# Attention plus mixture-of-experts block on 8 cores: gates transposed one step sooner and stored by ScalarE, first gate row loaded ahead of the spreads, bias part ahead of the odd head's split on GpSimd

## The chip, the cores and the metric

The kernel runs on the 8 cores of one Trainium2 chip, each core on its own half of one of four batches (every second token), with no communication. The metric is the device time in microseconds of the slowest core; lower is better.

## The reference, cut to what matters

```
x: (4, 1024, 128);  xn = layernorm(x)
attn = causal softmax attention, 16 heads of 64, of xn, @ w_u + b_u
ffn(xn):                                  # residual + gated experts
  z      = layernorm(xn) * gamma + beta
  probs  = softmax(z @ Wr + br); scores, idx = top_k(probs, 2)
  full_e = relu(z @ W1_e + b1_e) @ W2_e + b2_e          # e = 0..7
  c_e    = relu(b1_e) @ W2_e + b2_e;  c_total = sum_e c_e
  out    = xn + sum over the 2 selected e of score_e * (full_e - c_e + c_total)
return x + attn + ffn
```

## The kernel before, in words

A core handles 512 query tokens and 1024 keys. The main loop has 8 iterations `it` (a pair of heads and one expert each) of 8 steps `u`; a step is one unit, that is one block of 128 queries of one head. Every engine runs its own list in order, and semaphores join them. In a step TensorE (PE) computes the `scores` of the unit three ahead, the `transposes` of the probabilities of the current unit, and then the step's jobs from `aux_jobs`: hidden blocks `h` of the expert, `pv` (the function `weighted`, probabilities times values, of one head), projections `qk` of the pair after next, values `v`, the expert's output `y_first` and `y_second`. VectorE (DVE) takes row maxima (`row_max`, L766), the low parts of all splits (L752, L777) and the gated sum `add_expert` (L792, L794); ScalarE (ACT) the exponentials (L608), the high parts (L590, L619) and staging copies. Matrices are multiplied as a high and a low part, which is why everything is split.

Four PSUM banks are a ring. `ring_items` lists their users in the order of PE's jobs; a user takes the next bank and waits (`bank_is_read`) until the user four places before it has been read out (`freed`): a transposed chunk `t` by its `pT_lo` on DVE, a hidden block by its relu on ACT. The sequence around the gates in iteration 0 is: t6, t7 (unit 4), h3, t8 (unit 5), gates, qk6.

GpSimd (POOL) splits weights and the projections q and k (`split_qk`, L499 and L501), splits a normalized head output (`split_head`, L507 to L511, after DVE's `o_n`, L785) and adds the experts' bias part `add_bias_part` (L481 four times, L486 once) into `csum`. `split_qk(6)`, the first of pair 2, waits until both spreads of pair 1 have landed.

The SP queue issues most DMAs, in a written order, each behind the waits of those before it. `spread(pair, h)` (L349) copies the split q and k of a pair to the other half of the partitions with four DMAs: q_zd from q_hi, q_zd from q_lo, k_c from k_lo, k_c from k_hi. It waits until the pair's `split_qk` are done (`qk_lo`); `scores` of a head wait for it (`qk_in`). Ahead of `spread(it + 1, 1)` SP also waits for `ld_r`, the landing of the row of reciprocals `r_bc` of head 2 it, which ACT loads (L638). The gates (36 x 128) are transposed on PE (L1110), copied to `gateT` by ACT (L669), stored to DRAM by SP (L395), and each expert's row is loaded back as a broadcast over 128 partitions (`load_gates`, L336, into the two halves of `g_bc`). In iteration 0 the order on SP is: spread(1, 0), w1, wait for `ld_r`, spread(1, 1), store of the gates, `load_gates(0)`, `load_gates(1)`, then wqk and w2 of the next iteration. `add_expert(0)` waits for `load_gates(0)`.

Of the kernel before, what the change touches and what calls it, by code (L numbers as in the profile page):

```python
# [18 lines left out]
ACT = mybir.ActivationFunctionType  # L19
# [3 lines left out]
P = 128  # L23
# [13 lines left out]
def build(nc, x, later, params, w_qk, w_v, w_u, w_1, w_2, out):  # L37
# [17 lines left out]
    with ExitStack() as ctx:  # L55
# [134 lines left out]
        def aux_jobs(it, u):  # L190

            hidden, v = [("h", FB * it + f) for f in range(FB)], 4 + 2 * it
            if it == PAIRS - 1:
                return [hidden[0:2], [("pv", 2 * it - 1)], hidden[2:4], [("y_first", it), ("out", it - 1)],
                        [("y_second", it)], [("pv", 2 * it)], [], [("c_total", 0)]][u]
            more_v = v < 4 * GROUPS
            more_qk = [("qk", 3 * (it + 2) + k) for k in range(3)] if it + 2 < PAIRS else [None] * 3
            jobs = [([] if it else [("qk", 5)]) + hidden[0:1],
                    [("pv", 2 * it - 1)] if it else [],
                    hidden[1:2] + ([("v", v)] if more_v else []),  # L200
                    hidden[2:3],
                    hidden[3:4],
                    [("pv", 2 * it)] + ([] if it else [("gates", 0)]) + more_qk[0:1],
                    ([("out", it - 1)] if it else []) + ([("v", v + 1)] if more_v else []) + more_qk[1:2] + [("y_first", it)],
                    [("y_second", it)] + more_qk[2:3]][u]
            return [job for job in jobs if job]
# [94 lines left out]
        def _(sp):  # L301
# [10 lines left out]
            def load_wv(group):  # L312
                if group:
                    sp.wait_ge(wv_lo_done, group)
                sp.dma_start(wv_raw[:, :], w_v[group]).then_inc(ld_wv, 16)
# [17 lines left out]
            def load_gates(e):  # L333
                if e >= 2:
                    sp.wait_ge(acc_step, acc_no("y", e - 2))
                sp.dma_start(g_bc[:, e % 2, :], gate_rows[e:e + 1, :].to_broadcast([P, NQ])).then_inc(ld_g[e % 2], 16)  # L336
# [37 lines left out]
            for it in range(PAIRS):  # L374
                nxt = it + 1 < PAIRS
                if it + 2 < PAIRS:
                    load_wqk(it + 2)
                if it:
                    load_w2(it)
                if nxt:  # L380
                    spread(it + 1, 0)
                if it:
                    load_wu(it)
                if nxt:
                    load_w1(it + 1)
                if it % 2 and it // 2 + 2 < GROUPS:
                    load_wv(it // 2 + 2)
                if nxt:
                    sp.wait_ge(ld_r, 16 * (2 * it + 1))
                    spread(it + 1, 1)  # L390
                if it:
                    load_gates(it + 1)
                if it == 0:
                    sp.wait_ge(gT_sb, 1)
                    sp.dma_start(gate_dram, gateT[0:(NX + 1) * QB, :]).then_inc(gT_out, 16)  # L395
                    sp.wait_ge(gT_out, 16)
                    load_gates(0)
                    load_gates(1)
            sp.wait_ge(t_ready, chunk_no(UNITS - QB + 1))
            for i in range(2):  # L400
                sp.dma_start(res[HD * i:HD * (i + 1), :, :], x_t[0:HD, i::2, :]).then_inc(ld_res, 16)
# [6 lines left out]
        def _(pool):  # L408
# [58 lines left out]
            def split_w2(e):  # L467
                pool.wait_ge(ld_w2, 16 * (e + 1))
                if e:
                    pool.wait_ge(y_ready, e)  # L470
                nc.gpsimd.tensor_scalar(w2_hi[:, :], w2_raw[:, :], 1.0, 1.0, ALU.mult, ALU.mult).then_inc(w2_hi_done, 1)
                pool.wait_ge(w2_hi_done, e + 1)
                nc.gpsimd.tensor_tensor(w2_lo[:, :], w2_raw[:, :], w2_hi[:, :].bitcast(F32), ALU.subtract
                                        ).then_inc(w2_lo_done, 1)

            def add_bias_part(e):

                pool.wait_ge(w2_lo_done, e + 1)
                for f in range(FB):
                    c = w2_raw[:, P * f:P * (f + 1)]  # L480
                    nc.gpsimd.tensor_scalar(c, c, rb1[:, FB * e + f:FB * e + f + 1], 1.0, ALU.mult, ALU.mult).then_inc(c_scaled, 1)  # L481
                pool.wait_ge(c_scaled, FB * (e + 1))
                if e:
                    pool.wait_ge(c_added, e)
                v = csum[:, :, :].rearrange("p f h -> p (f h)")
                nc.gpsimd.tensor_tensor(v, v, w2_raw[:, :], ALU.add).then_inc(c_added, 1)  # L486
# [51 lines left out]
            for it in range(PAIRS):  # L538
                nxt = it + 1 < PAIRS
                if it == 0:  # L540
                    split_qk(4)
                    split_qk(5)
                split_w2(it)
                if it:
                    split_head(2 * it - 1)
                add_bias_part(it)
                if it + 2 < PAIRS:
                    split_wqk(it + 2)
                if nxt:
                    split_w1(it + 1)  # L550
                    split_head(2 * it)
                    split_wu(it)
                if it % 2 and it // 2 + 2 < GROUPS:
                    split_wv(it // 2 + 2)
                if it + 2 < PAIRS:
                    for k in range(3):
                        split_qk(3 * (it + 2) + k)

        @block.scalar
        def _(act):  # L560
# [97 lines left out]
            for it in range(PAIRS):  # L658
                nxt = it + 1 < PAIRS
                for u in range(STEPS):  # L660
                    unit = STEPS * it + u
                    transposed_hi(unit)
                    if slot_of(unit) == 2 and unit // QB < HEADS - 1:
                        store_recip(unit // QB)
                    for n in put_off(it, u - 1):
                        hidden_hi(n)
                    if ("gates", 0) in aux_jobs(it, u):
                        act.wait_ge(gT_ready, 1)
                        nc.scalar.activation(gateT[0:(NX + 1) * QB, :], ps[0:(NX + 1) * QB, ring_bank("gates", 0), 0:P], ACT.Copy  # L669
                                             ).then_inc(gT_sb, 1)  # L670
                    if unit + AHEAD < UNITS:
                        exponent(unit + AHEAD)
                    for kind, n in aux_jobs(it, u):
                        if kind == "qk":
                            stage_qk(n)
                        if kind == "v":
                            value_hi(n)
                        if kind == "h" and n not in put_off(it, u):
                            hidden_hi(n)
                    if unit % QB == 3 and unit < UNITS - 1:  # L680
                        load_recip(unit // QB)

# [513 lines left out]
```

## Time and profile before

| | |
|---|---|
| time, median of 2 runs | 231.08 us (229.98 and 232.18) |
| profiled execution: time / span of slowest core | 229.85 us / 228.1 us (core 6) |
| spans of the 8 cores | 224.1 to 228.1 us |
| PE busy | 213.2 us, 94% |
| DVE / ACT / POOL busy | 184.3 / 170.6 / 170.6 us |
| granted TensorE clock | 0.995 to 1.000 on the cores |

The time of an execution is 1.75 us more than the span of its slowest core. An iteration takes about 25 us; iteration 0 runs from about 26 to 47 us, iteration 1 to about 72 us. In the rows below the first two numbers of a timeline row are start and duration in us; a bracket gives the idle time of the engine before it and what ended it, and "issue" means that nothing the profile shows ended it.

### The profile page before, as it was taken

How to read it: one execution, taken by the hardware profiler on the slowest of the kernel's cores; microseconds unless marked ns; L12 is line 12 of the kernel's file. 1: busy time of each engine (PE TensorE's matmuls, PEld its weight loads, DVE VectorE, ACT ScalarE, POOL GpSimd, SP SyncE). 2: the span in 40 equal slices, each digit the busy share in tenths (PEclk: the TensorE clock that was granted, in tenths of full speed). 3: DMA queues.
4: the chain of work that ended last, by engine and by line, in shares of the span. 5: the costliest groups of instructions: out<-in, count | busy, mean ns of one | idle time of the engine just before them, and what ended most of it. 6: DMA issues, size and time to landing. Idle time of an engine off the chain costs nothing.

```text
span 228.1 us, 4094 instructions; the slowest of 8 cores (224.1 to 228.1 us)
## 1 busy us (share of the span) xinstructions
PE 213.2 (94%) x1249; PEld 181.1 (79%) x1249; DVE 184.3 (81%) x385; ACT 170.6 (75%) x359; POOL 170.6 (75%) x227
## 2 busy tenths in 40 slices
PE   7799889987999999999999999999999998999993
PEld 6587678866787897889897897789887887788893
DVE  2888799929886988969885988878796978898973
ACT  2577999845995789848986799758986887689621
POOL 6469695683997999799878999799979996545400
PEclk9999999999999999999999999999999999999999
DMA  5368084849638347653839255844756193940401
GB/s 141 94 176 171 2 160 96 164 94 214 156 82 203 87 85 195 124 153 83 212 94 213 72 116 163 164 134 92 172 133 163 46 184 102 202 162 0 95 0 46
DMA packets 17261, 28.78 MB, mean 126 GB/s; under 512 B 2296, under 2 KB 7128, under 8 KB 17240
## 3 DMA queue, kind: packets, MB, share of 16 engines
q1 hardware_dynamic: 14688, 24.44, 46.4%
q10 hardware_dynamic: 2552, 4.10, 6.9%
q8 instruction: 10, 0.16, 0.3%
q14 instruction: 11, 0.09, 0.1%
HBM read 14.05 MB, written 0.31 MB: 63 GB/s over the span
## 4 chain that ended last, share of the span: by engine, by line
PE 46%; DVE 18%; ACT 17%; issue 10%; DMA 5%; SPq 1%; ACTq 1%; DVEq 0%
PE ps L975 9%; PE ps L1018 8%; PE ps L988 7%; PE ps L929 7%; PE ps L931 6%; PE ps L930 6%; DVE pT_lo L777 5%; DVE hid_lo L752 4%; ACT prb L608 4%; DVE prb L766 4%; ACT pT_hi L619 3%; ACT h_st L584 3%; DMA r_bc<-recip_rows 2%; ACT hid_hi L590 2%; DMA gate_rows<-gateT 2%
## 5 line engine op out<-in xcount | busy, mean ns | idle before, releaser
L766 DVE CUSTOM_DVE_ANT_0 prb<-ps,mask 128x1024 f32<-128x1024 f32 (+1 forms) x64 | 52.2, 817 | 18.6 <-PE ps L975 18.1
L619 ACT ACTIVATE pT_hi<-ps 128x256 fp32r<-128x256 f32 (+1 forms) x96 | 47.5, 514 | 21.8 <-PE ps L988 21.7
L608 ACT ACTIVATE prb<-prb,nmax 128x1024 f32<-128x1024 f32 (+1 forms) x64 | 53.0, 829 | 13.4 <-DVE nmax L766 12.1
L777 DVE TENSOR_TENSOR pT_lo<-ps,pT_hi 128x256 fp32r<-128x256 f32 (+1 forms) x96 | 54.1, 592 | 6.6 <-ACT pT_hi L619 5.5
L988 PE MATMUL ps<-ident,prb 128*128 128x128 f32 x320 | 47.8, 274 | 1.2 <-DVE vv L758 1.1
L988 PEld LDWEIGHTS ps<-ident,prb 128*128 128x128 f32 x320 | 38.0, 141 | 7.7 <-DVE vv L758 1.6
L1018 PE MATMUL ps<-pT_hi,vv 128*128 128x512 f32 (+7 forms) x128 | 37.7, 314 | 1.5 <-DVE g_bc L792 1.5
L1018 PE MATMUL ps<-pT_lo,vv 128*128 128x512 f32 (+7 forms) x128 | 35.5, 314 | 0.0
L975 PE MATMUL ps<-k_hi,q_zd 128*128 128x256 f32 (+1 forms) x96 | 30.1, 367 | 0.5 <-DVE nmax L766 0.5
L752 DVE SCALAR_TENSOR_TENSOR hid_lo<-h_st,rb,hid_hi 128x512 fp32r<-128x512 f32 x32 | 29.7, 933 | 0.0
L975 PE MATMUL ps<-k_c,q_zd 128*128 128x256 f32 (+1 forms) x96 | 29.0, 357 | 0.0
L1018 PEld LDWEIGHTS ps<-pT_hi,vv 128*128 128x128 f32 x128 | 24.2, 189 | 2.7 <-issue 1.7
L1018 PEld LDWEIGHTS ps<-pT_lo,vv 128*128 128x128 f32 x128 | 24.3, 190 | 1.0
L590 ACT ACTIVATE hid_hi<-h_st,rb_neg 128x512 fp32r<-128x512 f32 x32 | 23.2, 725 | 1.0
L507 POOL TENSOR_SCALAR o<-o_n 128x512 fp32r<-128x512 f32 x14 | 8.7, 618 | 18.7 <-DVE o_n L785 15.9
L584 ACT ACTIVATE h_st<-ps,par 128x512 f32<-128x512 f32 x32 | 21.7, 678 | 0.0
L975 PEld LDWEIGHTS ps<-k_hi,q_zd 128*128 128x128 f32 x96 | 17.3, 188 | 4.9 <-DVE nmax L766 0.9
L975 PEld LDWEIGHTS ps<-k_c,q_zd 128*128 128x128 f32 x96 | 16.9, 188 | 3.2
L511 POOL TENSOR_TENSOR o<-o_n,o 64x512 fp32r<-64x512 f32 x14 | 18.0, 1285 | 1.2
L501 POOL TENSOR_TENSOR k_lo<-qk_st,k_hi 128x512 fp32r<-128x512 f32 x13 | 16.8, 1291 | 1.1
L602 ACT ACTIVATE qk_st<-ps 128x512 f32<-128x512 f32 x20 | 11.8, 590 | 5.0 <-PE ps L931 5.0
L929 PE MATMUL ps<-x2T_hi,w_hi 128*128 128x512 f32 x32 | 15.2, 476 | 0.1
(142 smaller groups left out, 469.8 us busy)
## 6 DMA issues: line engine op xcount, KB each, us to landing
w_raw<-w SPq DMA_DIRECT2D x16, 256.0 KB, 4.6
q_zd<-q_hi SPq DMA_DIRECT2D x15, 256.0 KB, 3.2
k_c<-k_lo SPq DMA_DIRECT2D x15, 256.0 KB, 3.9
k_c<-k_hi SPq DMA_DIRECT2D x15, 256.0 KB, 4.6
r_bc<-recip_rows ACTq DMA_DIRECT2D x15, 256.0 KB, 3.6
g_bc<-gate_rows SPq DMA_DIRECT2D x9, 256.0 KB, 5.6
q_zd<-q_lo SPq DMA_DIRECT2D x16, 128.0 KB, 3.2
wqk_raw<-w_qk SPq DMA_DIRECT2D x8, 128.0 KB, 5.0
```

What stands on the lines that cost most here:

```text
L511: nc.gpsimd.tensor_tensor(o_2[0:HD, head % 2, :], o_n[0:HD, :], o_1[0:HD, head % 2, :].bitcast(F32), ALU.subtract).then_inc(o_lo, 1)
L584: nc.scalar.activation(st, ps[:, ring_bank("h", n), :], ACT.Relu, bias=par[:, B1 + n:B1 + n + 1]).then_inc(h_relu, 1)
L590: nc.scalar.activation(hid_hi[:, n % FB, :], st, ACT.Identity, bias=rb1_neg[:, n:n + 1]).then_inc(h_hi, 1)
L608: nc.scalar.activation(v, v, ACT.Exp, bias=nmax[:, m], scale=-1.0, accum_out=rsum[:, head % 4, slot:slot + 1]).then_inc(exp_done, 1)
L619: nc.scalar.activation(pT_view(pT_hi[head % 2], unit, c), chunk_view(unit, c), ACT.Copy).then_inc(t_hi, 1)
L752: nc.vector.scalar_tensor_tensor(out=hid_lo[:, n % FB, :], in0=h_st[:, n % 2, :], scalar=rb1[:, n:n + 1], in1=hid_hi[:, n % FB, :].bitcast ...
L766: nc.vector.tensor_tensor_reduce(prb[slot_of(unit)][:, :], score_view(unit), mask[:, NK - n:NK], 1.0, MASKED, ALU.add, ALU.min, nmax[:, m] ...
L777: nc.vector.tensor_tensor(pT_view(pT_lo[head % 2], unit, c), chunk_view(unit, c), pT_view(pT_hi[head % 2], unit, c).bitcast(F32), ALU.subt ...
L929: pe.matmul(dst, w_hi, m_hi, start=start, stop=False)
L975: mm = pe.matmul(ps[:, b if slot >= 2 else 2, 0:nk], q_zd[h][:, part, q], keys[:, k0:k0 + nk], start=(part == 0), stop=(part == 1))
L988: mm = pe.transpose(ps[:, ring_bank("t", n), P * k:P * (k + 1)], prb[slot_of(unit)][:, P * (k0 + k):P * (k0 + k + 1)], ident[:, :])
L1018: mm = pe.matmul(ps[:, head_bank(head), q0:512], vv[head // GH % 2][:, kb, head % GH, :], pT[:, src], start=(kb == 0 and part == 0), stop= ...
```

## The change

Three edits. GpSimd: `add_bias_part(it)` runs before `split_head(2 * it - 1)` and not after it. Gates: the job moves from step 5 (behind `pv`) to step 4 (behind h3) of iteration 0; ACT copies them after the step's exponential and hidden block, then waits for its own copy and issues the store itself. SP: the store is gone from its list; it waits for the store's landing and loads gate row 0 ahead of the wait for `ld_r` and of spread(1, 1); row 1 is loaded behind that spread as before.

```
@@ aux_jobs
-                    hidden[3:4],
-                    [("pv", 2 * it)] + ([] if it else [("gates", 0)]) + more_qk[0:1],
+                    hidden[3:4] + ([] if it else [("gates", 0)]),
+                    [("pv", 2 * it)] + more_qk[0:1],
@@ block.sync
+                if it == 0:
+                    sp.wait_ge(gT_out, 16)
+                    load_gates(0)
                 if nxt:
                     sp.wait_ge(ld_r, 16 * (2 * it + 1))
                     spread(it + 1, 1)
-                if it:
-                    load_gates(it + 1)
-                if it == 0:
-                    sp.wait_ge(gT_sb, 1)
-                    sp.dma_start(gate_dram, gateT[0:(NX + 1) * QB, :]).then_inc(gT_out, 16)
-                    sp.wait_ge(gT_out, 16)
-                    load_gates(0)
-                    load_gates(1)
+                load_gates(it + 1)
@@ block.gpsimd
                 split_w2(it)
+                add_bias_part(it)
                 if it:
                     split_head(2 * it - 1)
-                add_bias_part(it)
@@ block.scalar (was ahead of the exponential of the step; now in its job loop)
-                    if ("gates", 0) in aux_jobs(it, u):
-                        act.wait_ge(gT_ready, 1)
-                        nc.scalar.activation(gateT[...], ps[...], ACT.Copy).then_inc(gT_sb, 1)
+                        if kind == "gates":
+                            act.wait_ge(gT_ready, 1)
+                            nc.scalar.activation(gateT[...], ps[...], ACT.Copy).then_inc(gT_sb, 1)
+                            act.wait_ge(gT_sb, 1)
+                            nc.scalar.dma_start(gate_dram, gateT[0:(NX + 1) * QB, :]).then_inc(gT_out, 16)
```

## Rows read from the trace of the kernel before

**Rows 1.** Spans of three of the cores.
```profile
core 0: 224.1 us, clock 1.000
...
core 3: 226.5 us, clock 0.995
...
core 6: 228.1 us, clock 0.999
```

**Rows 2.** Timeline of DVE, first gated product, cores 0, 3 and 6.
```profile
47.88 0.69 DVE L792 TENSOR_TENSOR g_bc<-ps,g_bc 128x512 f32<-128x512 f32 x1 [1.94 <-issue]
...
50.32 0.69 DVE L792 TENSOR_TENSOR g_bc<-ps,g_bc 128x512 f32<-128x512 f32 x1 [2.62 <-issue]
...
50.95 0.69 DVE L792 TENSOR_TENSOR g_bc<-ps,g_bc 128x512 f32<-128x512 f32 x1 [4.15 <-issue]
```

**Rows 3.** Chain that ended last, core 6: start, us, what.
```profile
35.05 4.55 DMA r_bc<-recip_rows
...
42.39 3.82 DMA gate_rows<-gateT
```

**Rows 4.** Timeline of ACT, cores 0, 6 (two rows) and 3.
```profile
38.21 0.26 ACT L669 ACTIVATE gateT<-ps 36x128 f32<-36x128 f32 x1
...
39.04 0.26 ACT L669 ACTIVATE gateT<-ps 36x128 f32<-36x128 f32 x1
39.74 1.15 ACT L608 ACTIVATE prb<-prb,nmax 128x1024 f32<-128x1024 f32 x1 [0.44 <-DVE nmax L766]
...
39.97 0.26 ACT L669 ACTIVATE gateT<-ps 36x128 f32<-36x128 f32 x1
```

**Rows 5.** DMA issues, us to landing: spread(1, 1) on cores 6, 3; end.
```profile
k_c<-k_hi SPq DMA_DIRECT2D x1, 256.0 KB, 5.0
...
k_c<-k_hi SPq DMA_DIRECT2D x1, 256.0 KB, 4.4
...
out<-prb ACTq DMA_DIRECT2D x1, 128.0 KB, 1.9
```

**Rows 6.** Source L336, core 6, 28 to 66 us: its two loads.
```profile
DMA to landing us min/median/max: 4.6/5.5/6.4
```

**Rows 7.** Windows, core 6: last numbers are DMA share and GB/s.
```profile
42.00:44.00 2.00, 2.00 (x11) 1.60 (x10) 2.00 (x3) 1.91 (x6) 1.83 (x3) 1.00 1.03 205
```

**Rows 8.** Timeline of POOL, core 6, split_qk(6).
```profile
46.80 0.62 POOL L499 TENSOR_SCALAR k_hi<-qk_st 128x512 fp32r<-128x512 f32 x1 [0.54 <-DMA k_c<-k_hi]
```

**Rows 9.** Timeline of SP, core 6: gate rows, spread(2, 0) first and last.
```profile
46.23 0.82 SPq L336 DMA_DIRECT2D g_bc<-gate_rows  x2
...
52.70 0.62 SPq L349 DMA_DIRECT2D q_zd<-q_hi  x1
...
54.83 0.63 SPq L349 DMA_DIRECT2D k_c<-k_hi  x1
```

**Rows 10.** Timeline of PE, first scores of pair 2, cores 0, 3, 6.
```profile
60.21 0.63 PE L975 MATMUL ps<-k_hi,q_zd 128*128 128x512 f32 x2
...
61.55 0.62 PE L975 MATMUL ps<-k_hi,q_zd 128*128 128x512 f32 x2
...
63.02 0.62 PE L975 MATMUL ps<-k_hi,q_zd 128*128 128x512 f32 x2
```

**Rows 11.** Timelines, core 6: DVE's pT_lo of unit 4; PE's transposes(5).
```profile
36.62 1.28 DVE L777 TENSOR_TENSOR pT_lo<-ps,pT_hi 128x512 fp32r<-128x512 f32 x2
...
36.15 0.38 PE L988 MATMUL ps<-ident,prb 128*128 128x128 f32 x2
```

**Rows 12.** Timelines, core 6: POOL's bias part and next even head; PE's project_out(0).
```profile
61.18 1.88 POOL L481 TENSOR_SCALAR w_raw<-w_raw,rb 128x128 f32<-128x128 f32 x4
63.14 1.28 POOL L486 TENSOR_TENSOR csum<-csum,w_raw 128x512 f32<-128x512 f32 x1
...
69.82 0.62 POOL L507 TENSOR_SCALAR o<-o_n 128x512 fp32r<-128x512 f32 x1 [1.24 <-DVE o_n L785]
...
68.42 0.48 PE L1028 MATMUL ps<-o,wu 128*128 128x512 f32 x1
```

More of the change, by code:

```diff
@@ L666, in _ @@
                         hidden_hi(n)
-                    if ("gates", 0) in aux_jobs(it, u):
-                        act.wait_ge(gT_ready, 1)
-                        nc.scalar.activation(gateT[0:(NX + 1) * QB, :], ps[0:(NX + 1) * QB, ring_bank("gates", 0), 0:P], ACT.Copy
-                                             ).then_inc(gT_sb, 1)
                     if unit + AHEAD < UNITS:
@@ L679, in _ @@
                             hidden_hi(n)
+                        if kind == "gates":
+                            act.wait_ge(gT_ready, 1)
+                            nc.scalar.activation(gateT[0:(NX + 1) * QB, :], ps[0:(NX + 1) * QB, ring_bank("gates", 0), 0:P],
+                                                 ACT.Copy).then_inc(gT_sb, 1)
+                            act.wait_ge(gT_sb, 1)
+                            nc.scalar.dma_start(gate_dram, gateT[0:(NX + 1) * QB, :]).then_inc(gT_out, 16)
                     if unit % QB == 3 and unit < UNITS - 1:
```

## The prediction

> **What bounds the kernel now.** I read the spans of the cores first, then the chain that ended last, then the timelines of the engines and of SP around the place where the chain leaves the engines. PE is busy 94% of the span, and from iteration 2 on the chain is PE's own work with short waits; there an iteration has nothing to lose to this change but what it adds. The exception is iteration 0. There the chain goes through DMAs: the row of reciprocals lands at 35.05 + 4.55 = 39.6 us, only then SP issues spread(1, 1), behind it the store of the gates at 42.39, which lands 3.82 later, at 46.21 [rows 3], and only then the two gate rows are issued [rows 9]. On core 6 DVE stands idle for 4.15 us ahead of `add_expert(0)` [rows 2]. "Issue" in that row hides a DMA: the wait is for gate row 0.
>
> How much does this wait cost the end? The cores are a natural experiment. Core 0 waits 1.94 us, core 3 2.62, core 6 4.15 [rows 2]; their spans are 224.1, 226.5 and 228.1 [rows 1]. Span less the start of that product is 176.2, 176.2 and 177.2, so a microsecond there is about a microsecond at the end, down to the shortest wait shown. Measured from the first scores of pair 2 (unit 16, in step 5 of iteration 1) instead, the rest is 163.9, 164.95 and 165.1 us [rows 1, 10]. So I make the sum at that point: what moves it moves the end.
>
> **Part 1, the DVE wait.** In the new order the copy of the gates and the pT_hi of unit 5 ahead of it change places on ACT, so the copy ends about when it now starts, and with 0.06 us for the wait on it the store can be issued at 39.10 on core 6, 40.03 on core 3 and 38.27 on core 0 [rows 4]. How long does this store take to land? The trace has two neighbours: 3.82 us for the same store, but on SP behind four spread pieces still draining, the last of which lands at about 39.6 + 2.1 + 5.0 = 46.7 [rows 3, 5, 9], and 1.9 us for an output store issued by ACT into empty queues [rows 5]. At 39.1 the reciprocals' load is about over and nothing else is in flight, so I take 2.0 and keep 1.9 to 3.8 for the range. SP then issues gate row 0 at 41.15 on core 6; it lands 4.6 to 6.4 later by the two loads there are [rows 6], and the first of these, 4.6, is its like: 45.8. DVE can use it at 46.8 at the earliest. The 4.15 us of waiting are gone, on core 0 the 1.94 too.
>
> The Trainium skill ("DMA: Bandwidth & Descriptors", section "Anatomy of one DMA — SWDGE (gpsimd) path") puts the fixed part of a DMA at about 2.0 us, most of it the receipt of the last write, for the path that GpSimd issues; as an estimate from that page this 18 KB store would take about 2.0, against 3.8 from the row of the same store. The output store's 1.9 agrees with it.
>
> **Part 2, what stands behind the gates on SP.** SP now waits for the store ahead of spread(1, 1), which before started at 39.6. New start on core 6: 39.10 + 2.0 + 0.45 (issue of one gate row, half of 0.82, and the gap) [rows 9] = 41.55, 1.9 us later; on core 3 it is 42.5 against 39.1, 3.4 later. Its last piece is issued 2.1 us after the first [rows 9] and lands 4.4 to 5.0 us after that [rows 5]; the 256 KB of gate row 0 now stand ahead of it in the same queue, and at 205 GB/s with the DMA engines full [rows 7] they take 1.28 us, of which the 0.41 of issue is already counted: 0.87 more. Middle: 4.7 + 0.9 = 5.6. So spread(1, 1) has landed at 41.55 + 2.1 + 5.6 = 49.25 on core 6.
>
> Who waits for it? PE's scores of unit 12, but PE's own work, late by part 3, reaches them at about the same time. The one that counts is `split_qk(6)` on POOL, which waits for both spreads of pair 1: it already waited 0.54 us for this one, starting at 46.80 [rows 8]. It now starts at 49.25. The three splits take until SP issues spread(2, 0): 52.70 - 46.80 = 5.9 us. That spread's last piece is issued 2.13 later [rows 9] and lands 4.7 after: 49.25 + 5.9 + 2.13 + 4.7 = 62.0 on core 6. The scores of unit 16 need it. They stand at 63.02 now [rows 10], and the piece of before landed at 54.83 + 5.0 = 59.8, so there were 3.2 us of slack, which the change uses up. PE, freed of the DVE wait, would be there at 63.0 less most of the 4.15, about 59.5, and now waits for the spread.
>
> Sum, by cores, as the new start of these scores: 38.27 / 40.03 / 39.10 for the store's issue on cores 0 / 3 / 6, plus 2.0 + 0.45 + 2.1 + 5.6 + 5.9 + 2.13 + 4.7 = 22.9: 61.15 / 62.9 / 62.0 against 60.21 / 61.55 / 63.02 [rows 10], that is +0.9 / +1.35 / -1.0. With the spans of [rows 1]: 225.0 / 227.85 / 227.1. The slowest core becomes core 3, at 227.85 instead of 228.1: **-0.25 us**. The cores that waited longest gain, the others lose, and the maximum stays.
>
> **Part 3, the transposition one step sooner.** It gives ACT nothing, which is the one to decide the time of the store. It moves the ring: gates now sit ahead of t8, so t8's bank was t6's, which is free only when DVE has done the first pT_lo of unit 4, 36.62 + half of 1.28 = 37.3 [rows 11]. Transposes(5) ran at 36.15; PE now stands for 1.1 us there. Before, t8's bank was h2's, and PE ran into it without a break. The delay reaches y_second, and with it DVE's earliest `add_expert(0)` moves from 46.8 to about 47.3. All of this ends before the landing of spread(1, 1), so I cost it at nothing; if the cover were gone (rival A) it costs 0.3 to 1.0. ACT's wait for its own copy and the issue (0.41 for one of SP's [rows 9]) come ahead of that pT_hi, and ACT has a gap of 0.44 ahead of the exponential of unit 8 [rows 4]: 0 to 0.3 late, covered too.
>
> **Part 4, GpSimd.** The bias part is 61.18 to 64.42, 3.2 us [rows 12]; put ahead, `split_head(1)` ends at about 64.4 instead of 61.2. PE's project_out(0) needs it at 68.42: 4 us of slack, and about 4 in later iterations. The total of POOL's list is the same, and its next wait, 1.24 us for the even head [rows 12], absorbs what the order can win where POOL waited for the odd head. In iteration 7 the bias part fills a wait, but PE never waited for its sum. Cost 0, between -0.3 and +0.2.
>
> **Against the times.** The profiled execution took 229.85 (span + 1.75), so the sum gives 229.6; the median of the two runs is 231.08, 1.2 above it, and by that it would be 230.8. I say 230.1, a little under the middle, since the fastest run and the profile agree at 229.9.
>
> **The rivals.** A, the wait is simply won: the store and gate row land sooner than I take, or spread(2, 0) is not what PE waits for. Then every core loses its whole DVE wait, 228.1 - 4.15 = 223.95 and 226.5 - 2.6 = 223.9; part 3 takes back 0.3 to 1.0: 224.2 to 224.9, and the time is 226.0 to 227.9 (profile's and median's base). For it speaks the 1:1 of the cores; against it that POOL already waited for this spread. Something between, the spread 1 us sooner than I have it, gives 228.9. B, slower: the store takes as long as before, 3.8 us. The mechanism is the same wait on SP, with the price one for one: spread(1, 1) another 1.8 us later, core 3's scores at 64.7, span 229.65, time 231.4 to 232.6. It makes the kernel slower than before as soon as store and landing exceed my value by 0.3 us on the slowest core. PE would also stand at the scores of unit 12. C, the change does not do what it says: DVE still waits for gate row 0 because the store is not early. Then both losses come together: 231 to 233.
>
> The Trainium skill ("DMA: Bandwidth & Descriptors", section "Issuing engines are not separate DMA queues") says that issuing from a second engine saves only sequencer time, since all queues share the same 16 DMA engines. By that rule the move to ACT wins nothing for a store that meets the spread's traffic, which is C; here the store leaves before the spread, and the DMA share of 1.03 in [rows 7] shows what it would meet later.
>
> **How the numbers follow.** The likeliest, the exchange of one wait for another: 0.52 (229.0 to 231.2). A, whole or in good part: 0.27. B: 0.17. C: 0.04. The range from 226.6 to 232.4 cuts the better half of A's band and the tail of B and C. A measurement can tell about 2%, 4.6 us. Faster by more needs less than 226.5: the good end of A, 0.12. Slower by more needs over 235.7, for which no case has a price: 0.02. Within: 0.86.
>
> **What the profile after would show.** No idle time ahead of L792 in iteration 0 (part 1). SP's spread(1, 1) at 41 to 43 us; POOL's first L499 of pair 2 idle for about 3 us until k_c has landed; PE idle for some 2 us ahead of the scores of unit 16, ended by k_c (part 2). PE idle for 1 us at transposes(5), ended by pT_lo (part 3). No wait of PE for the outputs of L511 (part 4). Wrong would make it a store landing that is not near 2 us, a spread that drains faster behind the gate row, and a slowest core whose delay comes from elsewhere than these rows.

## The result, and the profile after

Changed kernel: median **232.29 us** (230.56 to 234.64, 13 runs), beside 230.66 (228.21 to 247.25, 12 runs) for the kernel before on the same chip. The ratio is **1.0086** (95% interval 1.0050 to 1.0122): about 2.0 us slower, small but outside the uncertainty. The medians here and below are of all executions, while the ratios leave out those in which the cores of one half of the chip ran slow (2 of the 13 here), so a median can stand off its ratio. The value lies inside the predicted range, but the sign of the forecast, -0.25 us, is wrong. The profiled execution took 231.79 us with a span of 230.0 on core 6. Spans and granted clocks of the cores that answer to [rows 1]:

```profile
core 0: 227.3 us, clock 0.996
...
core 3: 227.1 us, clock 0.988
...
core 6: 230.0 us, clock 0.990
```

All but one of the eight cores now have a mean clock under 1.000.

First what the change was to do. DVE's timeline, core 6, the product of [rows 2]: no bracket, so no idle time ahead of it; the 4.15 us are gone and it stands 3.3 us earlier.

```profile
47.63 0.68 DVE L790 TENSOR_TENSOR g_bc<-ps,g_bc 128x512 f32<-128x512 f32 x1
```

The chain that ended last, core 6 (start, us, what), shows the exchange that the prediction described. The store, issued by ACT at 39.09, lands in 1.34 us; SP issues gate row 0 and only then spread(1, 1); the last piece of that spread takes 6.45 us; three splits on POOL; spread(2, 0); and PE's scores of unit 16 directly behind its landing.

```profile
39.09 1.34 DMA gate_rows<-gateT
40.45 0.34 SPq L336
40.90 0.62 SPq L349
...
42.92 6.45 DMA k_c<-k_hi
...
49.54 0.63 POOL k_hi L495
...
54.62 1.31 POOL k_lo L497
55.94 0.62 SPq L349
...
57.98 4.44 DMA k_c<-k_hi
62.46 1.20 PE ps L973 x4
```

POOL's timeline, core 6: the first split of pair 2, which waited 0.54 us in [rows 8], now waits 3.08.

```profile
49.54 0.62 POOL L495 TENSOR_SCALAR k_hi<-qk_st 128x512 fp32r<-128x512 f32 x1 [3.08 <-DMA k_c<-k_hi]
```

PE's timeline, core 6. The first row is transposes(5), with the 1.1 us of part 3. The second is the first scores of unit 16 (pair 2), which [rows 10] show without a wait at 63.02. The fourth was not in the prediction: the first scores of pair 3 (unit 24), one iteration later, wait again. The rows of L1026 are the first products of project_out(0) and project_out(1), a ruler for what comes next.

```profile
37.47 0.41 PE L986 MATMUL ps<-ident,prb 128*128 128x128 f32 x2 [1.11 <-DVE pT_lo L775]
...
62.46 0.74 PE L973 MATMUL ps<-k_hi,q_zd 128*128 128x512 f32 x2 [2.28 <-DMA k_c<-k_hi]
...
67.76 0.48 PE L1026 MATMUL ps<-o,wu 128*128 128x512 f32 x1
...
89.47 1.22 PE L973 MATMUL ps<-k_hi,q_zd 128*128 128x512 f32 x2 [2.34 <-DMA k_c<-k_hi]
...
96.10 0.47 PE L1026 MATMUL ps<-o,wu 128*128 128x512 f32 x1
```

The same places of the kernel before, PE's timeline, core 6 (project_out(0), 68.42, is in [rows 12]):

```profile
88.51 0.73 PE L975 MATMUL ps<-k_hi,q_zd 128*128 128x512 f32 x2
...
93.87 0.48 PE L1028 MATMUL ps<-o,wu 128*128 128x512 f32 x1
```

Read them as differences, after less before: unit 16 -0.56, project_out(0) -0.66, unit 24 +0.96, project_out(1) +2.23. The next five stand at +1.66, +1.73, +1.74, +1.16 and +1.84, and the spans differ by 1.9. So on this core the change was ahead at 68 us and behind for good at 96. It had made up part of that by project_out(5), at +1.16, and lost 0.7 again in iteration 7.

Core 6 was one of the two late cores of the kernel before. Over all eight cores, unit 16 is earlier on the three where it had been latest (cores 5, 6 and 3, by 1.45, 0.56 and 0.31 us) and later on the five others, by 0.37 (core 1) to 2.46 us (core 0). This is the exchange that the prediction described, late cores gain and the others lose, though it had core 3 lose.

Why does PE wait at unit 24? SP's timeline of the changed kernel, core 6, the last piece of spread(3, 0):

```profile
83.76 0.68 SPq L349 DMA_DIRECT2D k_c<-k_hi  x1
```

and of the kernel before:

```profile
83.87 0.78 SPq L349 DMA_DIRECT2D k_c<-k_hi  x1
```

This spread did not move. GpSimd, 3.2 us late at spread(2, 0) (55.94 against 52.70 in [rows 9]), had caught up to where it was, and no further. The two lists are tied to each other: GpSimd may split the next even head only when PE has done project_out(0) and DVE has normalized that head, and the splits that release spread(3, 0) come behind it. In the changed kernel that split starts at 69.11, right behind project_out(0) (POOL's timeline, core 6), against 69.82 in [rows 12]:

```profile
69.11 0.62 POOL L503 TENSOR_SCALAR o<-o_n 128x512 fp32r<-128x512 f32 x1 [0.16 <-PE ps L1027]
```
The DMA issues, us to landing of this last piece, before:

```profile
k_c<-k_hi SPq DMA_DIRECT2D x1, 256.0 KB, 4.6
```

83.87 + 4.6 = 88.47, and PE started its scores at 88.51. **The kernel before had no slack at this point**: PE's late start had been hidden behind a spread that was just as late. Four other cores of it (0, 4, 5 and 7) already waited here, 0.31 to 0.68 us. In the changed kernel the piece takes 5.7, 83.76 + 5.7 = 89.46, and PE, which was there at 87.13, waits 2.34. So 1.1 of the 2.34 us are a longer landing. It is long on cores 5, 6 and 7 (5.9, 5.7 and 5.4 us) and 4.6 to 4.7 on the others, as before the change (4.5 to 4.8); no run shows why.

The windows of core 6 (PE, PEld, DVE, ACT, POOL busy, then granted clock, DMA share, GB/s) show the second half of the loss. Behind this wait the granted clock is 0.50, the 1.2 GHz level, for some 2 us and more. From unit 24 to project_out(1) now takes 6.63 us, and 5.36 before: 1.3 us, which e7 below puts down to the clock.

```profile
88.00:90.00 2.00, 0.53 (x1) 0.50 (x2) 1.96 (x3) 1.97 (x6) 1.83 (x3) 0.74 0.88 251
90.00:92.00 2.00, 2.00 (x7) 1.55 (x6) 0.53 (x2) 0.53 (x1) 1.42 (x3) 0.50 0.14 33
92.00:94.00 2.00, 2.00 (x12) 1.83 (x12) 2.00 (x5) 1.52 (x3) 1.67 (x2) 0.90 0.19 41
```

Behind the 2.28 us at unit 16 the same core kept 1.00 (its windows 62 to 64 and 64 to 66), but core 4, with 2.32 us of waiting there, did not:

```profile
60.00:62.00 2.00, 0.17 (x1) 0.17 (x2) 1.59 (x3) 2.00 (x5) 1.83 (x4) 0.88 0.83 185
62.00:64.00 2.00, 2.00 (x7) 1.51 (x7) 0.42 (x2) 0.87 (x2) 1.83 (x3) 0.50 0.84 163
```

On core 3 a wait of 1.79 us was enough (PE's timeline, then the window):

```profile
61.24 1.16 PE L973 MATMUL ps<-k_hi,q_zd 128*128 128x512 f32 x2 [1.79 <-DMA k_c<-k_hi]
...
62.00:64.00 2.00, 2.00 (x7) 1.51 (x7) 1.59 (x2) 1.09 (x3) 1.75 (x4) 0.50 0.61 180
```

Over all cores the waits are 1.53 to 2.32 us at unit 16 and 0.63 to 2.34 at unit 24. Span less the start of unit 16, which the prediction held at 163.9 to 165.1, is 163.9 to 167.5, and the cores fall into two groups. Cores 0, 1 and 2 keep a clock of 1.00 through iterations 1 and 2, and their rest is 164.6, 163.9 and 164.3. Cores 3 to 7 each have one stretch at 0.50 there, and their rest is 165.9 to 167.5. No core of the kernel before has such a stretch in these iterations.

One more wait is new. PE's timeline, core 4, first product of project_out(6), in iteration 7:

```profile
211.10 0.48 PE L1026 MATMUL ps<-o,wu 128*128 128x512 f32 x1 [0.93 <-POOL o L507]
```

### The profile page after: what moved, and what is told of

Read it like the earlier page. It is cut to its first block, busy times and chain, and to the rows that moved or that the text cites. A ratio compares the mean times of both kernels' runs of the same rounds, so it can differ in the third digit from the quotient of the medians.

```text
span 230.0 us, 4094 instructions; the slowest of 8 cores (225.5 to 230.0 us)
## 1 busy us (share of the span) xinstructions
PE 214.8 (93%) x1249; PEld 182.0 (79%) x1249; DVE 185.4 (81%) x385; ACT 171.8 (75%) x359; POOL 170.7 (74%) x227
## 4 chain that ended last, share of the span: by engine, by line
PE 44%; DVE 15%; ACT 13%; DMA 9%; POOL 8%; issue 7%; SPq 3%; ACTq 1%; DVEq 0%; POOLq 0%
PE ps L1016 9%; PE ps L973 8%; DMA k_c<-k_hi 7%; PE ps L986 7%; PE ps L927 6%; PE ps L929 5%; PE ps L928 5%; DVE pT_lo L775 4%; DVE hid_lo L750 4%; DVE prb L764 3%; ACT prb L604 3%; POOL k_lo L497 3%; SPq L349 3%; ACT h_st L580 2%; ACT pT_hi L615 2%
## 5 line engine op out<-in xcount | busy, mean ns | idle before, releaser
L973 PE MATMUL ps<-k_hi,q_zd 128*128 128x256 f32 (+1 forms) x96 | 30.9, 377 | 5.1 <-DMA k_c<-k_hi 4.6
L750 DVE SCALAR_TENSOR_TENSOR hid_lo<-h_st,rb,hid_hi 128x512 fp32r<-128x512 f32 x32 | 32.0, 1004 | 0.0
L507 POOL TENSOR_TENSOR o<-o_n,o 64x512 fp32r<-64x512 f32 x14 | 19.2, 1370 | 1.2
L497 POOL TENSOR_TENSOR k_lo<-qk_st,k_hi 128x512 fp32r<-128x512 f32 x13 | 17.8, 1366 | 1.1
```

The source lines that it names most:

```text
L497: nc.gpsimd.tensor_tensor(lo, src, hi.bitcast(F32), ALU.subtract).then_inc(qk_lo, 1)
L750: nc.vector.scalar_tensor_tensor(out=hid_lo[:, n % FB, :], in0=h_st[:, n % 2, :], scalar=rb1[:, n:n + 1], in1=hid_hi[:, n % FB, :].bitcast ...
L973: mm = pe.matmul(ps[:, b if slot >= 2 else 2, 0:nk], q_zd[h][:, part, q], keys[:, k0:k0 + nk], start=(part == 0), stop=(part == 1))
```

## The experiments

Each ratio is to the kernel before, run on the same chip. The names of the theories are those of the expectations. The changed kernel is taken apart into four pieces: the store on ACT, SP's wait for it ahead of spread(1, 1), gate row 0 ahead of that spread, and GpSimd's order.

### e1: GpSimd's order alone

```
 (kernel before)
                 split_w2(it)
+                add_bias_part(it)
                 if it:
                     split_head(2 * it - 1)
-                add_bias_part(it)
```

> The kernel before with the GpSimd edit alone (bias part ahead of the odd head's split). Theory S (the loss comes from SP: spread(1, 1) behind the gate store and gate row 0, then split_qk(6) on GpSimd, then spread(2, 0), then PE's scores of unit 16): ratio to before 1.000, between 0.997 and 1.003, and the wait of DVE for gate row 0 stays. Theory P (the order on GpSimd costs, because the odd head's split is 3.2 us later and project_out or the even head follows later): ratio 1.005 to 1.010, with a wait of PE for the outputs of the odd head's split, or the GpSimd list later at split_head(2).

Measured: 233.17 us, ratio 1.0054 (1.0016 to 1.0092). Not free. POOL's timeline, core 4, in iteration 7, where no split of a next pair follows:

```profile
201.38 0.62 POOL L471 TENSOR_SCALAR w_hi<-w_raw 128x512 fp32r<-128x512 f32 x1 [4.39 <-DMA w_raw<-w]
...
203.97 1.73 POOL L481 TENSOR_SCALAR w_raw<-w_raw,rb 128x128 f32<-128x128 f32 x4
...
207.05 0.61 POOL L507 TENSOR_SCALAR o<-o_n 128x512 fp32r<-128x512 f32 x1
...
208.44 1.58 POOL L511 TENSOR_TENSOR o<-o_n,o 64x512 fp32r<-64x512 f32 x1
```

and PE's, same core:

```profile
210.12 0.48 PE L1028 MATMUL ps<-o,wu 128*128 128x512 f32 x1 [2.00 <-POOL o L511]
```

w2(7) lands late, GpSimd waits 4.39 us for it, and the bias part of 3.1 us (203.97 to 207.05) then stands ahead of the split that PE needs. Core 7 has the same pattern (4.05 and 1.84 us). On the three cores where w2(7) cost under 3 us (2.69, 1.57 and 1.40) PE waits 0.27 us on the first and not at all on the others; on the other three (3.08 to 3.34) it waits 0.60 to 0.73.

### e2: the step alone, store still on SP

```
 (kernel before)
-                    hidden[3:4],
-                    [("pv", 2 * it)] + ([] if it else [("gates", 0)]) + more_qk[0:1],
+                    hidden[3:4] + ([] if it else [("gates", 0)]),
+                    [("pv", 2 * it)] + more_qk[0:1],
 (ACT copies the gates in its list of jobs, without the store)
```

> The kernel before with the transposition of the gates one step sooner and ACT's copy in its new place; SP still stores, in its old order. Theory S: PE stands about 1 us at the transposes of unit 5, the row of reciprocals and so spread(1, 1) are where they were, ratio 1.000 (0.996 to 1.003). Theory R (the moved ring costs): the 1 us shows at the end, ratio 1.003 to 1.005.

Measured: 229.58 us, 0.9985 (0.9952 to 1.0017). No difference: the 1.1 us at transposes(5) cost nothing by themselves, as part 3 said.

### e3: the changed kernel with the gates in their old step

```
 (changed kernel)
-                    hidden[3:4] + ([] if it else [("gates", 0)]),
-                    [("pv", 2 * it)] + more_qk[0:1],
+                    hidden[3:4],
+                    [("pv", 2 * it)] + ([] if it else [("gates", 0)]) + more_qk[0:1],
 (and GpSimd's old order)
```

> The changed kernel with the GpSimd order and the step of the transposition of before: only ACT's store and SP's new order are left. Theory S: all of the loss is here, ratio to before 1.007 to 1.011, no wait of DVE for gate row 0, PE waits 1.5 to 2.5 us for k_c ahead of the scores of unit 16, and again 0.6 to 2.3 us ahead of unit 24. Theories P and R: ratio under 1.003.

Measured: 233.98 us (6 executions), 1.0198 (1.0152 to 1.0244), the slowest of all and far above the 1.007 to 1.011 expected. ACT's timeline, core 6: the copy, and the store behind it at 40.99, are 1.9 us later than in the changed kernel.

```profile
40.71 0.25 ACT L674 ACTIVATE gateT<-ps 36x128 f32<-36x128 f32 x1
```

PE's timeline, core 2 (the slowest, 234.0, clock 0.978); the first scores of units 12, 16 and 24 wait one after the other.

```profile
51.52 0.73 PE L973 MATMUL ps<-k_hi,q_zd 128*128 128x512 f32 x2 [1.53 <-DMA k_c<-k_hi]
...
64.69 1.22 PE L973 MATMUL ps<-k_hi,q_zd 128*128 128x512 f32 x2 [2.81 <-DMA k_c<-k_hi]
...
93.69 0.74 PE L973 MATMUL ps<-k_hi,q_zd 128*128 128x512 f32 x2 [1.64 <-DMA k_c<-k_hi]
```

This is the mechanism of rival B, the spread later one for one with the store. The copy is late because it stands in the old step and still behind that step's exponential; the kernel before had it ahead of the exponential, at 39.04 in [rows 4], and ACT's store with the copy in that place was not run. The counterpart of e3 with the new step is e10.

### e4: spread(1, 1) first, then the wait for the store

```
 (changed kernel)
-                if it == 0:
-                    sp.wait_ge(gT_out, 16)
-                    load_gates(0)
                 if nxt:
                     sp.wait_ge(ld_r, 16 * (2 * it + 1))
                     spread(it + 1, 1)
+                if it == 0:
+                    sp.wait_ge(gT_out, 16)
+                    load_gates(0)
                 load_gates(it + 1)
```

> The changed kernel, but SP issues spread(1, 1) first and then waits for the store and loads both gate rows; ACT's early store, the earlier step and the GpSimd order stay. Theory S: spread(1, 1) starts at 39.6 or so again, gate row 0 is issued about 4 us sooner than before, DVE waits 0 to 1 us, PE reaches unit 16 about 3 us sooner; the slowest core gains 2 to 3.5 us on before, ratio 0.985 to 0.991. A rival, that iteration 1 and 2 are bound by GpSimd and the spreads whatever DVE does: ratio 0.995 to 1.000, with PE waiting for k_c at unit 24 for 2 us or more.

Measured: 231.06 us, 1.0023 (0.9987 to 1.0059), not the 0.985 to 0.991 expected. With spread(1, 1) back in its place PE is early, and then iteration 7 takes it back: on core 6 GpSimd waits 4.34 us for w2(7) and PE, whose timeline this is, for the odd head.

```profile
208.97 0.47 PE L1026 MATMUL ps<-o,wu 128*128 128x512 f32 x1 [2.01 <-POOL o L507]
```

### e5: e4 with GpSimd's old order

```
 (e4)
-                add_bias_part(it)
                 if it:
                     split_head(2 * it - 1)
+                add_bias_part(it)
```

> As the kernel with the spread first (ACT's early store, step sooner, spread(1, 1) ahead of both gate rows), with GpSimd's order of before. Two-cost theory (SP's order costs at units 16 and 24, GpSimd's order costs in iteration 7 when w2(7) lands late): both costs are gone and the shorter DVE wait is left as a gain, ratio to before 0.987 to 0.995; PE's project_out(6) waits for nothing. Rival (iterations are bound by GpSimd and the spreads, the DVE wait is worth nothing): 0.997 to 1.002.

Measured: 227.86 us, **0.9924** (0.9887 to 0.9962). The store on ACT and the earlier step do win 0.8%, when neither the spread nor the odd head pays for it.

### e6: the changed kernel, old order in iteration 7 alone

```
 (changed kernel)
-                add_bias_part(it)
+                if nxt:
+                    add_bias_part(it)
                 if it:
                     split_head(2 * it - 1)
+                if not nxt:
+                    add_bias_part(it)
```

> The changed kernel, but in iteration 7 GpSimd does the odd head's split ahead of the bias part as before. Two-cost theory: the wait of project_out(6) (0.5 to 0.9 us on three cores of the changed kernel) is gone, and only the SP cost is left: ratio 1.003 to 1.007, against 1.0086 of the changed kernel. Rival (GpSimd's order is harmless, all of the loss is SP's): 1.008 to 1.010.

Measured: 231.78 us, 1.0078 (1.0045 to 1.0111). No core waits at project_out(6), yet nearly all the loss stays: the ratio is just above the range of the two-cost theory and just under that of its rival, and the interval holds much of both. On core 6 GpSimd even waits 5.25 us for w2(7) and PE not at all: the wait for w2(7) is harmless as long as the bias part is not between it and the odd head. The slowest core is 4, with a span of 230.6 and PE's waits of 2.09 us at unit 16 and 2.28 at unit 24; its windows, columns as above:

```profile
64.00:66.00 2.00, 2.00 (x7) 1.80 (x6) 1.69 (x5) 1.45 (x3) 1.75 (x4) 0.50 0.45 161
...
92.00:94.00 2.00, 2.00 (x7) 1.52 (x7) 1.24 (x3) 0.38 (x1) 1.83 (x4) 0.52 0.06 14
```

### e7: e6 with PE kept busy through the waits

The added products go into the PSUM bank of a head output that has already been read out (`o_norm`); nothing reads them.

```
 (e6)
                     unit = STEPS * it + u
+                    if it in (1, 2) and u == 5:
+                        pe.wait_ge(o_norm, 2 * it)
+                        for _ in range(7 if it == 1 else 4):
+                            pe.matmul(ps[:, O_BANK, :], xnT_hi[:, 0:P], xnT_hi[:, 0:512], start=True, stop=True)
```

> The previous kernel of this call with extra products on PE that nobody reads, ahead of the scores of unit 16 (7 of 512 columns, about 1.65 us) and of unit 24 (4, about 0.95 us), where PE waited 1.5 to 2.3 and 0.6 to 2.3 us. Clock theory (the granted clock falls to half behind those waits and that costs 1 to 2 us on the slowest core): no stretch under 0.99 in iterations 1 and 2, ratio lower than the previous kernel by 0.003 to 0.007. Rival (the clock costs nothing since PE is ahead there): same as the previous kernel or up to 0.003 slower.

Measured: 230.75 us, 1.0042 (1.0013 to 1.0071). The idle times ahead of the scores shrink to at most 1.5 us, and the granted clock stays at 1.00 in iterations 1 and 2 on all cores; in e6 it fell to the lower level there on seven of the eight. Window of core 6, just behind unit 16:

```profile
62.00:64.00 2.00, 2.00 (x11) 1.65 (x11) 1.31 (x2) 1.25 (x3) 1.83 (x3) 1.00 0.72 226
```

Against e6 on the same chip the ratio is 0.36% less. The two intervals overlap, so the size is only an indication. That it is PE's idling which brings the lower clock is shown by the windows: filling part of the idle time, and nothing else, took all the low stretches away.

### e8: e6 with nothing queued behind spread(1, 1) until it has landed

```
 (e6)
                     spread(it + 1, 1)
+                if it == 0:
+                    sp.wait_ge(qk_in[1], spread_done(1, 1))
                 load_gates(it + 1)
```

> The kernel with GpSimd's old order in iteration 7, and SP waits until spread(1, 1) has landed before it issues gate row 1, wqk and w2. Theory Q (the spread landed 6.4 us after its last issue and not 5.6 because transfers queued behind it share the DMA engines): its last piece lands 0.8 us or more sooner, scores of unit 16 as much sooner, ratio lower by 0.002 to 0.004, unless the late w2(1) takes it back. Rival (gate row 0 ahead of it is the whole delay): landing unchanged at 6.2 to 6.5 us, ratio same or higher, since w2(1) comes later.

Measured: 232.83 us (6 executions), 1.0124 (1.0071 to 1.0178). The last piece lands 5.8 us after its issue on core 6, against 6.45 in the changed kernel (DMA issues):

```profile
k_c<-k_hi SPq DMA_DIRECT2D x1, 256.0 KB, 5.8
```

That difference shows nothing, since core 6 of e6, the kernel that e8 was made from, has 5.8 as well. Over the eight cores the landing is 4.8 to 6.2 us here (mean 5.6) and 5.2 to 7.2 in e6 (mean 5.9). The means are 0.3 us apart, less than the cores of one kernel differ. Theory Q asked for 0.8 or more and is not borne out. And the weights now come late, so that PE stands further on for their split (PE's timeline, core 6):

```profile
61.86 0.73 PE L978 MATMUL ps<-k_hi,q_zd 128*128 128x512 f32 x2 [1.53 <-DMA k_c<-k_hi]
...
67.81 0.80 PE L932 MATMUL ps<-xnT_hi,wqk_hi 128*128 128x512 f32 x1 [2.20 <-POOL wqk_lo L430]
```

So the version is slower than e6.

### e9: e4 with GpSimd's old order in iteration 7 alone

```
 (e4)
-                add_bias_part(it)
+                if nxt:
+                    add_bias_part(it)
                 if it:
                     split_head(2 * it - 1)
+                if not nxt:
+                    add_bias_part(it)
```

> Spread first, with GpSimd's new order in iterations 0 to 6 and the old one in iteration 7 alone. Theory L (the new order costs only in iteration 7, where w2(7) lands late and the bias part then delays the odd head's split that project_out(6) needs): ratio as with the old order everywhere, 0.989 to 0.996, no wait of PE for the split in iteration 7. Rival (it costs in the middle iterations too, by the even head or the spreads): 0.998 to 1.003, as with the new order everywhere.

Measured: 227.82 us, **0.9915** (0.9878 to 0.9951), spans 223.3 to 225.3: faster than both kernels, 1.7% under the changed one by the two ratios. Together with e4 it puts the whole cost of GpSimd's order (1.0023 against 0.9915, 1.1%) into iteration 7; in the others it shows no cost. SP's timeline, core 6: spread(1, 1) at 39.23 and spread(2, 0) at 52.99, 2.95 earlier than in the changed kernel.

```profile
39.23 0.62 SPq L349 DMA_DIRECT2D q_zd<-q_hi  x1
...
41.99 2.59 SPq L336 DMA_DIRECT2D g_bc<-gate_rows  x2
...
52.99 0.62 SPq L349 DMA_DIRECT2D q_zd<-q_hi  x1
```

PE's timeline, core 6, units 16 and 24:

```profile
60.88 0.62 PE L976 MATMUL ps<-k_hi,q_zd 128*128 128x512 f32 x2
...
86.17 0.73 PE L976 MATMUL ps<-k_hi,q_zd 128*128 128x512 f32 x2 [0.30 <-DMA k_c<-k_hi]
```

DVE's timeline, core 6, the gated product:

```profile
49.01 0.69 DVE L793 TENSOR_TENSOR g_bc<-ps,g_bc 128x512 f32<-128x512 f32 x1 [1.22 <-issue]
```

DVE waits 1.22 us here, and still this kernel is 3.3 us ahead of the changed one at unit 24 and 2.3 ahead of the one before: GpSimd's loop has moved along with PE.

### e10: the changed kernel with GpSimd's old order

Edit:

```
 (changed kernel)
-                add_bias_part(it)
                 if it:
                     split_head(2 * it - 1)
+                add_bias_part(it)
```

> The changed kernel with GpSimd's order of before everywhere: SP's order, ACT's store and the earlier step are left. Theory S (two thirds or more of the loss is SP's): ratio 1.004 to 1.009, PE waits for k_c 1.5 to 2.3 us at unit 16 and 0.6 to 2.3 at unit 24, clock at half behind one of them on most cores. Rival (the two edits only cost together): under 1.003.

Measured: 231.61 us, 1.0064 (1.0031 to 1.0098), like e6. Unit 16 waits 1.5 to 2.5 us, unit 24 0.7 to 1.8. So ACT's store and SP's new order carry the loss without any help from GpSimd. e3 differs from it in the step of the gates alone: 1.0198 less 1.0064, 1.3%, is the price of a later store (by 1.9 us on core 6 of e3 against the changed kernel).

### e11: e6 with the wait alone ahead of spread(1, 1), both gate rows behind it

```
 (e6)
                 if it == 0:
                     sp.wait_ge(gT_out, 16)
-                    load_gates(0)
                 if nxt:
                     sp.wait_ge(ld_r, 16 * (2 * it + 1))
                     spread(it + 1, 1)
+                if it == 0:
+                    load_gates(0)
                 load_gates(it + 1)
```

> The changed kernel with GpSimd's old order in iteration 7, and SP waits for the store ahead of spread(1, 1) but issues both gate rows behind it: the wait without the 256 KB ahead. Theory split: the spread starts 0.45 us sooner and its last piece lands 5.0 us after issue or so instead of 6.4, in all 1.3 to 1.8 us sooner at unit 16; DVE waits 0 to 1.5 us for gate row 0 again, which PE does not feel; ratio 0.998 to 1.003. Rival (the wait for the store is all of it, the row ahead nothing): as with the row ahead, 1.006 to 1.009.

Measured: 229.97 us, 1.0010 (0.9976 to 1.0043). SP's timeline, core 6: the spread starts at 40.29, 0.6 earlier than in the changed kernel, and its last piece, now with no row of 256 KB ahead, lands 4.4 us after its issue; spread(2, 0) starts 2.5 earlier.

```profile
40.29 0.62 SPq L349 DMA_DIRECT2D q_zd<-q_hi  x1
...
53.40 0.62 SPq L349 DMA_DIRECT2D q_zd<-q_hi  x1
```

The other cores have 4.4 to 4.7 us for this landing, and one 5.5 (mean 4.6). DVE waits again, 0.92 to 3.29 us and more than the 0 to 1.5 expected, for a kernel that is 0.7% faster than e6. Row 0 ahead of the spread thus costs 0.7%, the wait for the store (e11 against e9) 0.95%.

### e12: e5 with gate row 1 loaded behind w2(1)

```
 (e5)
                     load_w2(it)
+                if it == 1:
+                    load_gates(1)
 ...
-                load_gates(it + 1)
+                if it:
+                    load_gates(it + 1)
```

> The version with spread first and GpSimd's old order, and gate row 1 issued behind w2(1) and not behind row 0. If row 0 shares the DMA engines with row 1, DVE's wait (0 to 1.5 us there) shrinks by 0.3 to 1 us and w2(1) lands a little sooner: ratio to before 0.988 to 0.992. Rival: nothing changes, 0.992 to 0.994.

Measured: 228.06 us, 0.9920 (0.9880 to 0.9959), the same as e5. DVE's wait did not shrink: it is up to 3.09 us here (core 6) and was up to 1.50 in e5. So nothing is gained by moving the second row, and the sharing that the expectation supposed does not show.

## Why the prediction was wrong

**The step that failed: that the span less the start of the first scores of pair 2 (unit 16) is constant.** The prediction made its sum at unit 16 because "what moves it moves the end", and took this from cores of one execution. But on a core that is late at unit 16, GpSimd's loop of splits and spreads is late as well: cores 5 and 6 of the kernel before, with unit 16 at 63.0, issue the last piece of spread(3, 0) at 83.9, the six others, with unit 16 at 60.1 to 61.6, at 81.0 to 82.5. The cores never showed PE moving alone. Nor did they price the wait of DVE: between cores 0 and 3 the product of [rows 2] moves by 2.44 us, and only 0.68 of these are wait. The change moves PE one way (the wait of DVE gone) and this loop the other. On core 6 the sum for unit 16 was 62.0 and the trace shows 62.46, near enough (the latest core was forecast at 62.9 and stands at 62.67); with the constant rest of 165.1 the span would be 227.6. It is 230.0, since the rest is 167.5. The missing 2.4 us are in the rows above. Up to unit 24 it is 1.5: PE meets spread(3, 0), which has not moved, and whose last piece here also lands 1.1 us later after its issue. Behind that wait it is 1.3, the clock. The rest of the kernel gives 0.3 back, iteration 7 included. The kernel before had 0.04 us of slack at unit 24 of this core, in rows that were there to be read: the prediction followed the chain to the first wait that takes the place of the old one and stopped.

**The terms of the sum, core 6.** Predicted 39.10 + 2.0 + 0.45 + 2.1 + 5.6 + 5.9 + 2.13 + 4.7 = 62.0. Measured 39.09 + 1.36 + 0.45 + 2.02 + 6.62 + 6.40 + 2.04 + 4.48 = 62.46, each from the start of one row to the next. The store is 0.6 cheaper, the landing of spread(1, 1) 1.0 dearer, the splits 0.5 dearer: errors that nearly cancel, which is luck. The landing was taken from rows without a gate row ahead, and 0.87 us were added for it. Over the eight cores it is 4.4 to 5.5 us without the row (e11, mean 4.6) and 5.4 to 6.45 with it (the changed kernel, mean 5.9): the row costs 1.3 us, and core 6 has the longest landing of all. The forecast by cores failed: unit 16 stands at 62.67 and 61.24 on cores 0 and 3, for 61.15 and 62.9. Which core is late differs from one execution to the next.

**Part 1 was right**: DVE's wait is gone, the store issues at the forecast time and lands sooner than taken. Rival C is out. The Trainium skill ("DMA: Bandwidth & Descriptors", section "Issuing engines are not separate DMA queues") says that a second issuing engine saves only sequencer time. The changed kernel does not test this for a store that meets other traffic, as its store left into idle DMA engines (the last two numbers of the window on core 6):

```profile
39.00:39.50 0.50, 0.50 (x6) 0.50 (x5) 0.50 (x1) 0.10 (x2) 0.00 (x0) 1.00 0.00 0
```

**Part 2 was right in its mechanism and short in its reach.** Rival A, the wait simply won, is refuted by the changed kernel. In e9, where the spread does not wait, about half of it comes true: 0.85% or 2.0 us, of the 3.2 to 3.9 us that A would have taken off the slowest core. Rival B had the direction, and e3 shows that its mechanism is real at 1.3% for 1.9 us, but it is not what made this kernel slower: the store took less than expected, not more. Store and landing together are 0.4 us above the values taken (7.98 against 7.6 on core 6), and with the constant rest that would still have given a faster kernel, 227.6.

**Part 3 was right** (e2 has the same wait, 1.09 us on core 6, and no difference in time). One remark of it holds only against the kernel before: the step "gives ACT nothing" because there the copy stood ahead of the exponential. With the copy behind the exponential, as in the changed kernel, the old step makes the store 1.9 us later (e3).

**Part 4 was wrong.** It costed GpSimd's order at nothing, "in iteration 7 the bias part fills a wait, but PE never waited for its sum". PE does not wait for the sum but for the odd head, which the bias part now delays. The 4 us of slack were read in iteration 1 and carried over to iteration 7, where GpSimd first waits for w2(7); that wait, 1.35 to 2.73 us in the profiled execution of before, reached 4.39 in e1. Alone it costs 0.5% (e1), and 1.0 to 1.1% where PE is early (e4 against e5 and e9). On top of the other losses of the changed kernel it adds 0.1% (1.0086 against 1.0078), inside the uncertainty.

**The clock was not in the prediction at all.** The level of 0.50 behind PE's waits costs 1.3 us where it occurs (5.28 us from unit 24 to project_out(1) on core 6 of e7, where it does not, against 6.63), and the cores without it kept the old rest; over the kernel e7 indicates 0.4%.

In sum, by the ratios, from e9 to the changed kernel: the spread waits for the store, +0.95%; gate row 0 ahead of it, +0.7%; GpSimd's order in iteration 7, +0.1%. What the change itself wins, 0.85%, is less than the first two. Each ratio is uncertain by 0.3 to 0.4%, and they come from three chips: the first two terms are clear of that, the third is not. Why w2(7) keeps GpSimd waiting 1 us on one core and 5 on another was not tried. The trace of e6 only divides it: on core 6 (5.25 us) w2(7) is issued 2.0 us later than on core 5 (1.08 us) and takes 7.2 us to land against 4.5.

## What to carry to other kernels

When two loops on different engines feed each other, a wait that disappears from one is worth only the slack of the other at every later meeting point; walk through at least one whole further iteration and compare landing and use there. A correlation between the cores of one execution prices a delay that hits all engines of a core together, not the speed-up of one engine. When a short transfer is wanted sooner, start it earlier but do not make a queue of large, more urgent transfers wait for it: here that turned a gain of 0.8% into a loss of 0.9%. And the landing of a transfer is better read on all cores: for what is queued behind spread(1, 1), one core of e8 against one of the changed kernel suggests 0.65 us, and eight against the eight of e6 give 0.3.

## What the runs showed of the hardware

The 18 KB store issued by ACT with nothing else in flight landed 1.34 us after its issue. The Trainium skill ("DMA: Bandwidth & Descriptors", section "Anatomy of one DMA — SWDGE (gpsimd) path") has about 2.0 us of fixed cost for a transfer issued by GpSimd; this row is for another path, and is a third below it.

A load of 256 KB issued ahead on the same queue lengthened the landing of the last piece of spread(1, 1) from 4.6 to 5.9 us, mean of eight cores; at the 205 GB/s of [rows 7] its bytes alone would take 1.3, as an estimate. Taking away what was queued behind it changed the mean by 0.3 us (5.9 in e6, 5.6 in e8), less than the cores differ among themselves.

The granted clock after a wait of PE is not a function of its length alone: 1.79 us brought core 3 to 0.50, 2.28 us left core 6 at 1.00, both at unit 16 of the changed kernel, and in e3 core 6 kept 1.00 through 2.86 us. And the landing of one and the same load, w2(7), let GpSimd wait between 0.76 us (e5, core 5) and 5.25 (e6, core 6), both with the same order in that iteration: a margin that one trace shows is one sample.
